# A mixture-of-experts stage on one core: from three orders of pages and units of two blocks to one order by expert and units of four blocks

## The chip, the core and the metric

The program runs on one core of one Trainium2 chip. The core has five engines with instruction streams of their own: TensorE (PE in the rows; its weight loads are PEld), VectorE (DVE), ScalarE (ACT), GpSimd (POOL) and SyncE (SP). SP and ACT issue DMAs from their own streams, and so does POOL for indirect ones; all of them run on the core's 16 DMA engines. The metric is the device time of one execution in microseconds (us), less is better.

## What is computed

Two layers over 32 sequences of 64 tokens, 2048 tokens of 256 values in all (16 tiles of 128 tokens). The last part, which is the one that the change touches, is a mixture of experts. Each token picks 8 of 160 experts:

```
logits = x @ router_w.T + expert_bias[None, :]
top_w, top_idx = top_k(sigmoid(logits), 8)
top_w = top_w / (sum(top_w) + 1e-09) * 2.5
h1 = silu(einsum('th,eih->eti', x, w_gate))          # 256 -> 128
routed = einsum('eti,ehi->th', h1 * combine.T, w_down) # 128 -> 256
return routed + shared, added to x
```

A computation over every expert and every token would be twenty times too much, so the kernel sorts the 16384 pairs of a token and an expert into pages of 64 rows of one expert each, in DRAM. The inputs are heavily skewed: by the reference's own routing, 111 of the 160 experts are chosen at all, and the pairs need 329 pages.

## The kernel before, in words

Everything up to 1075 us (two attention layers, two small networks, the router and the scatter of rows into pages) is the same in both kernels but for a few small table instructions. While the router goes over the 16 tiles, POOL scatters each token's row to 8 places in `xs_d` (L727); a page is opened for an expert when its last one is full.

**The order of pages.** `order_pages` (L746 to L799) sorts the 416 page numbers by a key and writes two tables: `table[0]`, which expert's weights each of the slots needs, and `table[1]`, which page each block reads. The key is the expert, and above it the *epoch* in which the page was opened: `count_pages` marks tiles 0 to 7, 8 to 11 and 12 to 15 as three epochs, which hold 9, 2 and 2 *turns* of 32 pages. There are 32 buffers (slots) for weights, 256 KB each. In an epoch a slot gets as many consecutive pages as there are turns, so a slot whose next page is of the same expert keeps its weights: the number in the table is then over 1000, and a DMA with such a number moves nothing (`skip_entire_dma`). It is issued all the same.

**The loop over doubles.** The function `experts` (L901) goes over 104 *doubles*. A double is two blocks of 128 rows, a block two pages, so a double needs four weight buffers. Per double:

- `rows_sp` and `rows_act` (L956, L964): four fetches of a page (64 rows of 1088 bytes) into the ring `xg`, which holds 16 doubles. Of every eight fetches three are issued by SP and five by ACT, after a read of page numbers into registers (TENSOR_LOAD, L950). ACT issues them six doubles ahead (`AHEAD`).
- `load` (L937): weights of two doubles at a time, eight DMAs on SP, after TensorE has done `down` of the doubles that held the buffers.
- `turn` (L977): four transposes of the rows; DVE copies them from PSUM to `xgT` (L987).
- `up` (L989): eight matmuls (two records each in the trace); ACT applies Silu on the way from PSUM (L1003).
- `flip` (L1005): two transposes of the hidden values; DVE copies them (L1014).
- `down` (L1016): four matmuls (two records each); DVE copies 128x512 results to `y` (L1029), and POOL scatters them to `y_d` with two indirect DMAs (L1033), by the pair numbers that came with the rows.

TensorE's order in an iteration m is down(m-4), flip(m-3), up(m-1), turn(m). In between DVE computes the routing weights (`weigh`, L1036).

**Adding up.** Tile t's 8 x 128 results lie in 1 MB of `y_d`. Since the first epoch's pages are done after 72 doubles, `read_early` (L1078) reads tiles 0 to 7 during doubles 82 to 100, and DVE adds them (`add_early`, L1086, 64 instructions at L1094) between the other work; tiles 8 to 11 are read when two thirds of the rest, or all but the last buffers, are free. After the last double only tiles 12 to 15 are read; DVE adds a tile in eight steps (L1180), or TensorE does it with diagonal matrices of the weights that ACT makes (`spread`, L1056). Then each tile is stored.

## Time and profile before

| | |
|---|---|
| median of 3 runs | 1550.95 us (1546.87 to 1560.17) |
| the profiled execution | 1557.44 us |
| its span, first to last instruction | 1555.3 us |
| mean granted TensorE clock | 0.945 |
| busy, share of the span | PE 86%, DVE 64%, ACT 37%, POOL 35% |
| first copy of results to y (L1029) | 1097.7 us |
| last one | 1524.8 us |

A row of the profile names the engine, the source line, the operation, what it writes and reads, and how often it occurs. Busy time says how long an engine worked; what decides is which wait ends last in a stretch. The chain of waits follows that back from the last instruction. "issue" as a releaser means that the engine waited for nothing that the profile shows, "remote" that the update that ended the wait has no known sender in the records. Matmul records overlap, so start times of groups are a better measure than their busy time.

### The profile page before, as it was taken

Reading aid. Unit: us, or ns where it says so; the run is one execution under the profiler, and the core shown is the slowest. Engines: PE = TensorE matmul, PEld = TensorE weight load, DVE = VectorE, ACT = ScalarE, POOL = GpSimd, SP = SyncE. Lnnn points to the kernel's source line nnn. Section 1 sums busy time; section 2 is a strip of 40 time slices with the busy share of each in tenths; the row PEclk is TensorE's granted clock in tenths of the full one; section 3 lists DMA queues with packets and bytes.
Section 4 is the critical chain, followed back from the end, with each engine's and each line's share of the span. In section 5 each row is a group of like instructions: output and inputs, shape, how many; then the busy total and the mean of one; then the engine's idle time right before and its main releaser. Section 6 shows DMA issues by size and latency. Waiting matters only on the chain. (4 is left out here: it accounts for less than half of the span.)

```text
span 1555.3 us, 34391 instructions
## 1 busy us (share of the span) xinstructions
PE 1333.2 (86%) x11447; PEld 894.9 (58%) x11447; DVE 993.1 (64%) x2798; ACT 573.4 (37%) x1696; POOL 549.0 (35%) x721
## 2 busy tenths in 40 slices
PE   7999999999996899888888888865787787887784
PEld 4666666676664566666656666654455554554453
DVE  3765666666654577888777888664555555554676
ACT  3454444545432655565545565421000000001110
POOL 1101101111000135555545555552344454444453
PEclk9999999999996999999999999987898999989897
DMA  8523132331300011111111110125998886787655
GB/s 249 171 81 108 62 122 76 107 108 62 122 1 27 15 36 64 47 58 47 58 54 63 51 54 33 48 91 181 300 291 252 255 260 213 225 280 231 209 171 209
DMA packets 132798, 198.03 MB, mean 127 GB/s; under 512 B 24165, under 2 KB 91396, under 8 KB 130704
## 3 DMA queue, kind: packets, MB, share of 16 engines
q1 hardware_dynamic: 66672, 110.22, 22.6%
q10 hardware_dynamic: 49824, 50.96, 10.6%
q0 software_dynamic: 16128, 34.67, 6.4%
q8 instruction: 93, 1.52, 0.4%
q14 instruction: 81, 0.66, 0.1%
HBM read 184.59 MB, written 78.25 MB: 169 GB/s over the span
## 5 line engine op out<-in xcount | busy, mean ns | idle before, releaser
L1033 POOL DMA_INDIRECT y_d<-y,xg x208 | 208.8, 1004 | 259.6 <-DVE y L1029 218.0
L1003 ACT ACTIVATE ex<-bank 128x256 f32<-128x256 f32 x104 | 39.9, 383 | 406.7 <-PE bank L998 196.6
L987 DVE COPY ex<-bank 128x512 f32<-128x512 f32 x104 | 71.7, 690 | 173.4 <-remote 93.5
L727 POOL DMA_INDIRECT xs_d<-xw,slot_id x128 | 133.1, 1040 | 35.5 <-issue 31.2
L426 ACT ACTIVATE ex<-bank,nmC 128x256 f32<-128x256 f32 x256 | 119.6, 489 | 8.6 <-DVE nmC L420 8.1
L439 PE MATMUL bank<-ident,ex 128*128 128x128 f32 x512 | 81.0, 283 | 26.8 <-DVE pTC L445 13.3
L439 PEld LDWEIGHTS bank<-ident,ex 128*128 128x128 f32 x512 | 57.5, 142 | 73.5 <-issue 32.5
L983 PE MATMUL bank<-ident,xg 128*128 128x128 f32 x416 | 77.5, 315 | 11.3 <-DMA xg<-xs_d 10.0
L420 DVE TENSOR_REDUCE nmC<-bank 128x2 f32<-128x512 f32 x128 | 81.9, 683 | 7.8 <-PE bank L411 7.8
L1029 DVE COPY y<-bank 128x512 f32<-128x512 f32 x104 | 71.6, 688 | 20.2 <-issue 9.2
L1666 POOL COPY recxB<-recB 128x128 f32<-128x128 f32 x32 | 8.4, 292 | 177.2 <-DVE recB L1661 177.2
L1327 POOL TENSOR_TENSOR stB<-stB,small 128x1 f32<-128x1 f32 x32 | 20.2, 633 | 140.9 <-DVE stB L1324 140.9
L1464 ACT ACTIVATE sm<-sm,nm 128x256 f32<-128x256 f32 x128 | 63.5, 501 | 15.8 <-DVE nm L1456 15.8
L1356 PE MATMUL bank<-cT,wk0a 128*128 128x512 f32 x128 | 63.1, 617 | 7.1 <-DMA wk0b<-in_wk0b 7.1
L983 PEld LDWEIGHTS bank<-ident,xg 128*128 128x128 f32 x416 | 49.1, 154 | 31.6 <-issue 20.9
L219 ACT COPY vvC<-bank 128x512 f32<-128x512 f32 x32 | 17.2, 589 | 118.9 <-PE bank L214 118.9
L1380 PE MATMUL bank<-wv0a,cT 128*128 128x512 f32 x128 | 60.3, 593 | 0.1
L411 PE MATMUL bank<-kTC,qxC 32*128 32x256 f32 x512 | 50.0, 426 | 10.4 <-ACT ex L426 10.0
L479 PE MATMUL bank<-pTC,vvC 128*32 128x128 f32 x1024 | 43.0, 277 | 16.9 <-issue 16.9
L426 ACT ACTIVATION_READ_ACCUMULATOR ex<-bank,nmC 128x1 f32 x256 | 56.7, 221 | 0.0
L998 PE MATMUL bank<-pTC,ex 128*64 128x128 f32 x416 | 31.6, 299 | 25.7 <-issue 14.2
L1010 PE MATMUL bank<-ident,ex 128*128 128x128 f32 x208 | 48.8, 319 | 3.1 <-ACT ex L1003 3.1
(382 smaller groups left out, 3403.5 us busy)
## 6 DMA issues: line engine op xcount, KB each, us to landing
xs_d<-zeros ACTq DMA_DIRECT2D x16, 1768.0 KB, 7.1
pTC<-in_wexp SPq DMA_DIRECT2D x104, 256.0 KB
xg<-xs_d ACTq DMA_DIRECT2D x260, 68.0 KB
cT<-in_ctx SPq DMA_DIRECT2D x32, 512.0 KB, 3.8
wh<-in_wexp SPq DMA_DIRECT2D x52, 256.0 KB
cT<-in_wexp SPq DMA_DIRECT2D x52, 256.0 KB
kTC<-in_wexp SPq DMA_DIRECT2D x52, 256.0 KB
vvC<-in_wexp SPq DMA_DIRECT2D x52, 256.0 KB
```

The source lines that it names most:

```text
L411: last = pe.matmul(bank[hp][:, 256 * b:256 * b + 256], qx[z][rows, m, b, :, :].rearrange("p h t -> p (h t)"), kT[z][rows, m, 256 * b:256 * ...
L420: D.done(i, "dve", dve.tensor_reduce(nm[:, u, :], bank[hp][:, :].rearrange("p (b n) -> p b n", b=2), AX.X, ALU.max, negate=True), f"m{u}")
L426: last = act.activation(ex[:, u, 256 * b:256 * b + 256], bank[hp][:, 256 * b:256 * b + 256], ACT.Exp, bias=nm[:, u, b:b + 1], accum_out=su ...
L439: last = pe.transpose(bk[:, q * P:(q + 1) * P], ex[:, u, q * P:(q + 1) * P], ident[:, :])
L727: pool.indirect_dma_start(out=xs_d, out_offset=bass.IndirectOffsetOnAxis(ap=slot_id[z][:, k:k + 1], axis=0), in_=xw[z][:, k, :], in_offset ...
L983: last = pe.transpose(bk[:, (2 * c + g) * P:(2 * c + g + 1) * P], xg[:, m % FETCHED, g, c * P:(c + 1) * P], ident[:, :])
L987: T.done("dve", dve.tensor_copy(xgT[m % HELD], bk[:, :]))
L1029: D.done("dve", dve.tensor_copy(y[:, n, :, :].rearrange("p g n -> p (g n)"), bk[:, :]))
L1033: pool.indirect_dma_start(out=y_d, out_offset=bass.IndirectOffsetOnAxis(ap=who, axis=0), in_=y[:, n, g, :], in_offset=None, bounds_check=l ...
L1356: pe.matmul(bank[m][:, :], wka[:, m * P:(m + 1) * P], cT[z][:, 0, :], start=True, stop=False)
L1380: pe.matmul(bank[q][:, :], cT[z][:, 0, q * P:(q + 1) * P], wva[:, :], start=True, stop=False)
L1464: last = act.activation(sm[:, j, n, :], sm[:, j, n, :], ACT.Exp, bias=nm[:, h:h + 1], scale=-1.0, accum_out=sums[:, h:h + 1])
```

## The change

There is one order of pages, by expert alone: the epochs, and with them the mark in `count_pages`, are gone. All 13 turns form one grid, and a slot gets 13 consecutive pages. By the routing of the reference this asks for 129 real loads of weights where the three epochs ask for 200; 416 are issued in both. The loop goes over 52 *units* of two doubles (four blocks, eight pages). One ACTIVATE and one copy of 128x512 serve a whole unit in `up` and `flip`. TensorE's order in an iteration is turn(m), flip(m-1), down(m-2), up(m). Per unit SP issues two fetches (before on average three) and ACT six (before five), after one read of eight numbers; ACT issues them two units ahead, behind the ACTIVATE of `up`. The buffers `xgT` stay four doubles deep, `hidden` and `h` two units. `weigh` has 12 steps per tile and ends with unit 48. All reads of `y_d` and all additions stand behind the last unit: 16 tiles of 1 MB into eight buffers, ten tiles added by DVE and six by TensorE (the last one by both, as before), with 48 diagonal matrices made by ACT after the last `down`.

```diff
-AT_ONCE = 2
 PAIRS = TOKENS * TOPK
 TURNS = -(-((PAIRS + EXPERTS * (PAGE - 1)) // PAGE) // SLOTS)
 PAGES = SLOTS * TURNS
-EARLY = 2
-EPOCH_KEYS = 256
-EPOCHS = ((8, 9), (4, 2), (4, 2))
+UNITS = DOUBLES // 2
+AT_SP = 2
 ROWS = PAGES * PAGE
 CHUNKS = -(-PAGES // P)
 PAGE_BITS = 9
...
-            load_weights(nc, a, table, range(EARLY), w, s_w)
+            load_weights(nc, a, load_numbers(nc, mybir.EngineType.SP, table[0], 0, 8), 0, w, s_w)
...
-def load_weights(nc, a, table, doubles, w, s_w):
-
-    sp, first = nc.sync, 4 * doubles[0]
-    _, which = nc.values_load_multi_w_load_instructions(table[0][0:1, first:first + 4 * len(doubles)], engines=[mybir.EngineType.SP])
-    for m in doubles:
-        for k in range(4):
-            sp.dma_start(w[m % DEEP * 4 + k], a["wexp"][bass.ds(which[4 * m + k - first], 1)].rearrange("a p n -> (a p) n"),
-                         bounds_check="skip_entire_dma").then_inc(s_w[m % DEEP], 16)
...
+def load_numbers(nc, engine, words, m, n):
+
+    return nc.values_load_multi_w_load_instructions(words[0:1, 8 * m:8 * m + n], engines=[engine])[1]
...
+def load_weights(nc, a, which, m, w, s_w):
+
+    for k in range(8):
+        nc.sync.dma_start(w[m % DEEP * 8 + k], a["wexp"][bass.ds(which[k], 1)].rearrange("a p n -> (a p) n"),
+                          bounds_check="skip_entire_dma").then_inc(s_w[m % DEEP], 16)
...
-    UP, FLIP, DOWN, AHEAD, WEIGHED = 1, 3, 4, 6, 9
-    FETCHED, RESULTS, HELD = 16, 6, 4
+    FLIP, DOWN, AHEAD, WEIGHED = 1, 2, 2, 12
+    FETCHED, RESULTS, HELD = 16, 6, 2
...
-        whole, partial, half_k = (8, 9, 11, 12, 14), (10, 13, TILES - 1), TOPK // 2
...
+        sums = "ddp" * 5 + "p"
+        diags = [t for t in range(TILES) if sums[t] == "p"]
...
         def load(m):
-            for n in range(m, m + AT_ONCE):
-                D.wait(sp, "pe", n - DEEP)
-            load_weights(nc, a, table, range(m, m + AT_ONCE), w, s_w)
-
...
-        def rows_sp(m):
-            upper = numbers(mybir.EngineType.SP, 0, 2 * m, 3)
+            page = load_numbers(nc, mybir.EngineType.SP, table[1], m, 4)
             room_for(sp, m)
-            for g in range(2):
-                fetch(sp, m, g, 0, upper[g])
-            room_for(sp, m + 1)
-            fetch(sp, m + 1, 0, 0, upper[2])
+            for k in range(AT_SP):
+                fetch(sp, m, k // 2, k % 2, page[k])
+            if m:
+                which = load_numbers(nc, mybir.EngineType.SP, table[0], m, 8)
+                D.wait(sp, "pe", 2 * (m - DEEP) + 1)
+                load_weights(nc, a, which, m, w, s_w)
...
         def rows_act(m):
-            if m % 2 == 0:
-                held["lower"] = numbers(mybir.EngineType.Activation, 1, 2 * m, 4)
-                room_for(act, m)
-                for g in range(2):
-                    fetch(act, m, g, 1, held["lower"][g])
-            else:
-                upper = numbers(mybir.EngineType.Activation, 0, 2 * m + 1, 1)
-                room_for(act, m)
-                for g in range(2):
-                    fetch(act, m, g, 1, held["lower"][2 + g])
-                fetch(act, m, 1, 0, upper[0])
+            page = load_numbers(nc, mybir.EngineType.Activation, table[1], m, 8)
+            room_for(act, m)
+            for k in range(AT_SP, 8):
+                fetch(act, m, k // 2, k % 2, page[k])
 
         def turn(m):
-            bk = bank[m % 2]
-            pe.wait_ge(s_g[m % FETCHED], (m // FETCHED + 1) * 64)
-            T.wait(pe, "dve", m - 2)
-            for c in range(2):
-                for g in range(2):
-                    last = pe.transpose(bk[:, (2 * c + g) * P:(2 * c + g + 1) * P], xg[:, m % FETCHED, g, c * P:(c + 1) * P], ident[:, :])
-            T.done("pe", last)
-            T.wait(dve, "pe", m)
-            U.wait(dve, "pe", m - HELD)
-            T.done("dve", dve.tensor_copy(xgT[m % HELD], bk[:, :]))
+            pe.wait_ge(s_g[m % (FETCHED // 2)], (m // (FETCHED // 2) + 1) * 128)
+            for d in (2 * m, 2 * m + 1):
+                bk = bank[d % 2]
+                T.wait(pe, "dve", d - 2)
+                for c in range(2):
+                    for g in range(2):
+                        last = pe.transpose(bk[:, (2 * c + g) * P:(2 * c + g + 1) * P], xg[:, d % FETCHED, g, c * P:(c + 1) * P], ident[:, :])
+                T.done("pe", last)
+                T.wait(dve, "pe", d)
+                U.wait(dve, "pe", m - HELD)
+                T.done("dve", dve.tensor_copy(xgT[d % 4], bk[:, :]))
...
         def up(m):
             bk = bank[2 + m % 2]
-            pe.wait_ge(s_w[m % DEEP], (m // DEEP + 1) * 64)
-            T.wait(pe, "dve", m)
+            pe.wait_ge(s_w[m % DEEP], (m // DEEP + 1) * 128)
+            T.wait(pe, "dve", 2 * m + 1)
             U.wait(pe, "act", m - 2)
-            for g in range(2):
...
-        def read_early(t):
-            if t == 0:
-                sp.wait_ge(s_wts, 1)
-                landed(sp, EARLY_DOUBLES)
-            if t >= 3:
-                sp.wait_ge(s_added, TOPK * (t - 2))
-            read(sp, t)
...
-        turns_done = [sum(turns for _, turns in EPOCHS[:n + 1]) for n in range(len(EPOCHS))]
-        EARLY_TILES, EARLY_DOUBLES, MIDDLE_DOUBLES = EPOCHS[0][0], DEEP * turns_done[0], DEEP * turns_done[1]
-        when_read = dict(zip((82, 84, 86, 90, 92, 94, 98, 100), range(EARLY_TILES)))
-        ADD_FROM, ADD_EACH, SPREAD_FROM = 83, 3, 78
...
-        rows_sp(0)
-        rows_sp(2)
-        for m in range(EARLY, DOUBLES, AT_ONCE):
+        for m in range(UNITS):
             load(m)
-            if m + 2 < DOUBLES:
-                rows_sp(m + 2)
-            if m in when_read:
-                read_early(when_read[m])
-        for m in range(DOUBLES + DOWN):
-            if m + AHEAD < DOUBLES:
-                rows_act(m + AHEAD)
+        for m in range(UNITS + DOWN):
+            if m < UNITS:
+                turn(m)
+            if FLIP <= m < UNITS + FLIP:
+                flip(m - FLIP)
             if DOWN <= m:
                 down(m - DOWN)
-            if FLIP <= m < DOUBLES + FLIP:
-                flip(m - FLIP)
-            if UP <= m < DOUBLES + UP:
-                up(m - UP)
-            if m < DOUBLES:
-                turn(m)
-                weigh(2 * m)
-                weigh(2 * m + 1)
-            for n in range(ADD_EACH * (m - ADD_FROM), ADD_EACH * (m + 1 - ADD_FROM)):
-                if 0 <= n < TOPK * EARLY_TILES:
-                    add_early(n)
-            if 0 <= m - SPREAD_FROM < len(diagonals):
-                spread(m - SPREAD_FROM)
-
+            if m < UNITS:
+                up(m)
+                if m + AHEAD < UNITS:
+                    rows_act(m + AHEAD)
+                for b in range(4 * m, 4 * m + 4):
+                    weigh(b)
...
-        landed(sp, MIDDLE_DOUBLES)
-        for t in (8, 9):
-            sp.wait_ge(s_added, TOPK * (t - 2))
-            read(sp, t)
-        D.wait(sp, "pe", DOUBLES - DEEP + 1)
-        for t in (10, 11):
-            read(sp, t)
...
         for queue in (sp, act):
-            landed(queue, DOUBLES)
-        read(sp, 12)
-        read(act, 13)
-        read(sp, 14)
-        read(act, TILES - 1, slice(0, half_k))
-        read(act, TILES - 1, slice(half_k, TOPK), s_late)
-        for t in range(6, EARLY_TILES):
-            sp.wait_ge(s_added, TOPK * (t + 1))
-            store(sp, t)
-
-        pe.wait_ge(s_diag, len(diagonals))
-        for n, t in enumerate(partial):
-            bk = bank[n]
+            for n in range(RESULTS):
+                queue.wait_ge(s_y[n], 32 * ((DOUBLES - n - 1) // RESULTS + 1))
+        for t in range(TILES):
+            gone = t - RING
+            if gone >= 0:
+                if sums[gone] == "p":
+                    sp.wait_ge(s_mix, place[gone] + 1)
+                else:
+                    sp.wait_ge(s_sum[place[gone] % 2], (place[gone] // 2 + 1) * TOPK)
+            queue = act if t < RING and t % 2 else sp
+            if t < TILES - 1:
+                queue.dma_start(g[t % RING], mine[t]).then_inc(s_row[t % RING], 16)
+            else:
+                queue.dma_start(g[t % RING][:, 0:TOPK // 2, :], mine[t][:, 0:TOPK // 2, :]).then_inc(s_row[t % RING], 16)
+                queue.dma_start(g[t % RING][:, TOPK // 2:TOPK, :], mine[t][:, TOPK // 2:TOPK, :]).then_inc(s_late, 16)
+        for n in range(len(diag)):
+            spread(n)
...
```

On TensorE, in the middle of the expert loop. L1023 is down, L1010 flip, L998 up, L983 turn; the names in front of `ex` or behind the arrow are the weight buffers. Before:

```order
1006 L983 MATMUL bank<-ident,xg 128x128 x4
1007 L1023 MATMUL bank<-wh,ex 64x256 x4
1008 L1010 MATMUL bank<-ident,ex 128x128 x2
1009 L998 MATMUL bank<-cT,ex 64x128
1010 L998 MATMUL bank<-kTC,ex 64x128
1011 L998 MATMUL bank<-cT,ex 64x128
1012 L998 MATMUL bank<-kTC,ex 64x128 x5
1013 L983 MATMUL bank<-ident,xg 128x128 x4
```

Now, where L950 is turn, L977 flip, L991 down and L965 up:

```order
994 L950 MATMUL bank<-ident,xg 128x128 x8
995 L977 MATMUL bank<-ident,ex 128x128 x4
996 L991 MATMUL bank<-pTC,ex 64x256 x8
997 L965 MATMUL bank<-wf,ex 64x128
998 L965 MATMUL bank<-cT,ex 64x128
999 L965 MATMUL bank<-wf,ex 64x128
1000 L965 MATMUL bank<-cT,ex 64x128 x6
1001 L965 MATMUL bank<-kTC,ex 64x128
```

A group is twice as long, the transposes of both kinds follow each other, and turn, which waits for the fetched rows, stands at the head of the iteration and no longer at its end.

On ACT, in the same loop, fetches (L953) and Silu (L1003) before:

```order
848 L1003 ACTIVATE ex<-bank 128x256
849 L950 TENSOR_LOAD tern
850 L953 ISA
851 L953 DMA xg<-xs_d 64x272
852 L953 ISA
853 L953 DMA xg<-xs_d 64x272
854 L953 ISA
855 L953 DMA xg<-xs_d 64x272
856 L1003 ACTIVATE ex<-bank 128x256
```

Now, from the second fetch of one unit to the Silu (L970) of the next:

```order
810 L924 ISA
811 L924 DMA xg<-xs_d 64x272
812 L924 ISA
813 L924 DMA xg<-xs_d 64x272
814 L924 ISA
815 L924 DMA xg<-xs_d 64x272
816 L924 ISA
817 L924 DMA xg<-xs_d 64x272
818 L924 ISA
819 L924 DMA xg<-xs_d 64x272
820 L970 ACTIVATE ex<-bank 128x512
```

Six fetches stand in a row between two ACTIVATEs where three or two did.

On SP, the last issues of the program before (L1076 reads a tile of results, L1141 stores one):

```order
1339 L1076 DMA spots<-y_d 128x2048
1340 L1076 DMA XN<-y_d 128x2048
1341 L1076 DMA pTC<-y_d 128x2048 x2
1342 L1141 DMA out<-X 128x256 x6
1343 L1076 DMA xg<-y_d 128x2048 x2
1344 L1141 DMA out<-X 128x256 x2
```

Now, behind the last load of weights (L887):

```order
1226 L887 DMA xw<-in_wexp 128x512
1227 L1075 DMA xg<-y_d 128x2048 x2
1228 L1075 DMA ex<-y_d 128x2048
1229 L1075 DMA pTC<-y_d 128x2048
1230 L1075 DMA xg<-y_d 128x2048 x4
1231 L1075 DMA ex<-y_d 128x2048 x2
1232 L1075 DMA pTC<-y_d 128x2048
1233 L1077 DMA pTC<-y_d 128x1024
1234 L1078 DMA pTC<-y_d 128x1024
```

All tiles are now read behind the last unit, eleven of them and the last one's two halves by SP and four by ACT.

## Rows read from the trace of the kernel before

**Rows 1.** Busy time by stretch: us, PE, PEld, DVE, ACT, POOL, PE clock, DMA share, GB/s.
```profile
1075.00:1098.00 23.00, 13.09 (x76) 9.00 (x76) 6.12 (x23) 1.15 (x3) 0.00 (x0) 0.50 0.98 284
1133.00:1400.00 267.00, 215.97 (x1920) 136.62 (x1919) 147.33 (x427) 24.53 (x64) 125.24 (x128) 0.91 0.82 253
1474.00:1526.00 52.00, 44.50 (x394) 28.02 (x394) 40.29 (x83) 6.62 (x19) 29.62 (x30) 0.94 0.59 191
```

**Rows 2.** Line 1029, the copies of results: duration min/median/max ns, first and last start.
```profile
L1029 DVE COPY y<-bank x104: 679/690/692, 1097.7 to 1524.8; 128x512 f32<-128x512 f32 x104
```

**Rows 3.** Groups by line, 1133 to 1400 us: busy, mean ns, idle before.
```profile
L1029 DVE COPY y<-bank 128x512 f32<-128x512 f32 x64 | 44.1, 690 | 12.2 <-issue 6.6 <-PE bank L1023 3.6 <-DVE junk L1043 0.8
```

**Rows 4.** The chain of waits, one double pair: start us, us, what.
```profile
1212.84 1.02 PE bank L1023 x8
1213.86 0.37 PE bank L1010 x2
1214.23 1.02 PE bank L998 x16
1215.26 0.59 PE bank L983 x4
...
1217.22 2.33 issue
```

**Rows 5.** Timeline of that stretch: start, us, engine, line, idle before it and releaser.
```profile
1213.75 3.38 SPq L897 DMA_DIRECT2D wh<-in_wexp  x4
...
1215.19 0.66 PE L983 MATMUL bank<-ident,xg 128*128 128x128 f32 x4
...
1218.70 0.38 ACT L1003 ACTIVATE ex<-bank 128x256 f32<-128x256 f32 x1 [6.03 <-remote]
1218.76 0.69 DVE L987 COPY ex<-bank 128x512 f32<-128x512 f32 x1 [3.68 <-remote]
```

**Rows 6.** Timeline, TensorE's weight loads at the seams between groups.
```profile
1209.96 0.20 PEld L1010 LDWEIGHTS bank<-ident,ex 128*128 128x128 f32 x2 [0.39 <-issue]
...
1212.19 0.42 PEld L983 LDWEIGHTS bank<-ident,xg 128*128 128x128 f32 x4 [0.17 <-issue]
```

**Rows 7.** Waits from 1133 to 1400 us: engine, line, releaser: total us, times, longest.
```profile
ACT ex L1003 <- remote: 80.0, 14, 6.4
DVE ex L987 <- remote: 60.5, 18, 4.1
```

**Rows 8.** Timeline near the end of the loop, where no DMA of SP or ACT is issued.
```profile
1506.86 1.08 PE L1023 MATMUL bank<-pTC,ex 128*64 128x256 f32 x8 [0.77 <-DVE ex L1014]
...
1509.85 1.08 PE L1023 MATMUL bank<-wh,ex 128*64 128x256 f32 x8
```

**Rows 9.** Timeline, fetches issued by ACT and SP: start, us, how many.
```profile
1219.22 1.79 ACTq L953 DMA_DIRECT2D xg<-xs_d  x3
...
1074.97 4.69 SPq L953 DMA_DIRECT2D xg<-xs_d  x6
...
1079.98 1.11 PE L983 MATMUL bank<-ident,xg 128*128 128x128 f32 x4 [9.46 <-DMA xg<-xs_d]
```

**Rows 10.** ACT's copies of 128x512 in another stage, by line.
```profile
L219 ACT COPY vvC<-bank x32: 585/589/593, 483.5 to 983.5; 128x512 f32<-128x512 f32 x32
```

**Rows 11.** The chain of waits, DMA pieces and the end of the program.
```profile
1384.91 7.65 DMA pTC<-in_wexp
...
1427.67 2.63 DMA y_d<-y,xg
...
1528.65 5.55 DMA y_d<-y,xg
...
1534.26 6.93 DMA xg<-y_d
...
1553.13 0.42 DVE X L1190
```

**Rows 12.** Busy time by stretch at the end, columns as in rows 1.
```profile
1534.00:1536.00 2.00, 0.00 (x0) 0.00 (x0) 0.00 (x0) 0.00 (x0) 0.00 (x0) 0.50 0.31 61
1538.00:1540.00 2.00, 0.00 (x0) 0.00 (x0) 0.00 (x0) 0.00 (x0) 0.00 (x0) 0.50 1.05 442
1550.00:1552.00 2.00, 0.00 (x0) 0.00 (x0) 1.89 (x5) 0.00 (x0) 0.00 (x0) 1.00 0.06 17
```

**Rows 13.** Timeline, additions by DVE at the end, and the diagonals' line.
```profile
1525.44 0.48 DVE L1180 SCALAR_TENSOR_TENSOR X<-spots,wts,X 128x256 f32<-128x256 f32 x1
...
1531.77 0.48 DVE L1180 SCALAR_TENSOR_TENSOR X<-pTC,wts,X 128x256 f32<-128x256 f32 x1
...
L1060 ACT ACTIVATE xw<-ident,wts x20: 392/392/393, 1411.1 to 1496.6; 128x128 f32<-128x128 f32 x20
```

220 lines of the change are left out of this document (95 added, 125 removed).

## The prediction

> **What bounds the kernel now.** I read the busy time by stretch first. In the expert loop, 1133 to 1400 us, TensorE is busy 216 of 267 us at a granted clock of 0.91, DVE 147, POOL 125 and ACT 25, and the DMA engines carry 253 GB/s [rows 1]. So TensorE is the fullest engine but stands about a fifth of the time. The copies of results give the pace: 64 in 267 us [rows 3], 8.34 us for two doubles, which is one unit of the new loop. Over the whole loop it is 427.1 us from the first to the last [rows 2], or 51.5 units of 8.29 us. Behind the last copy's start 30.5 us are left, to the end of the span at 1555.3 us.
>
> The chain of waits shows where the 8.3 us go. A double costs TensorE 1.02 + 0.37 + 1.02 + 0.59 = 3.0 us, a pair of them 6.0, and then comes a stretch of 2.33 us that the chain calls issue [rows 4]. The sum is the pace. The timeline of that place tells what the stretch is: `up` ends at 1215.26 and `turn` at about 1215.8, but Silu starts at 1218.70 and DVE's copy to `xgT` at 1218.76, both ended by "remote", while SP issues weights from 1213.75 on for 3.38 us [rows 5]. ACT and DVE so hear of TensorE's work some 3.4 us late, once in a pair: 14 such waits of ACT and 18 of DVE make up the 32 pairs of the stretch [rows 7]. Near the end of the loop, where neither SP nor ACT issues a DMA, two groups of `down` start 3.0 us apart and nothing of it is left [rows 8]. What exactly delays the signal I can't read from the trace; that it goes with a burst of issues I can.
>
> **The change, part by part.** *TensorE's groups.* At the seam between two groups the weight loads stand 0.17 us, and 0.39 us ahead of flip [rows 6]; four seams a double, 0.17 + 0.39 + 0.17 + 0.17 = 0.90, 1.8 us a unit. Groups twice as long have half the seams, and flip behind turn no longer waits for a short predecessor: about 1.0 us is left. A unit takes TensorE 6.0 - 0.8 = 5.2 us. If that alone set the pace, with the stall unchanged at 2.3, it would be 7.5 us.
>
> *ACT.* Silu comes once for a 128x512 result and not twice for 128x256. A copy of that size takes ACT 0.589 us elsewhere [rows 10] against 2 x 0.38 [rows 5]. ACT is not full, so this is worth nothing by itself. What counts is what now stands behind it: six fetches in one row, three take 1.79 us [rows 9], so 3.6 us, and only two units ahead, where six doubles (three units) were the lead before.
>
> *The new ring.* That makes a circle which did not bind before: `up(m)` ends, Silu starts 0.15 us later, 0.59 us, six fetches 3.6 us, the last one's landing (call it L), `turn(m+2)`, and TensorE's unit of 5.2 us to the end of `up(m+2)`. Two units take 5.2 + 0.15 + 0.59 + 3.6 + L = 9.54 + L. For L the trace has two rows: an indirect piece of the same loop takes 2.63 us [rows 11], and the first fetches of the loop, whose issue began at 1074.97 and takes 0.78 us each, let the first transposes begin at 1079.98, about 3.4 us behind the issue of the first two [rows 9]. Without any stall the circle is 6.1 to 6.5 us a unit, already above TensorE's 5.2. But the late signal lies on this circle, at the step from `up` to Silu, and adds its 3.4 us, at most 3.7 (DVE's idle in [rows 5]). With it, L counts as 6.0 to 7.1, and the pace is 7.8 to 8.3 us; if the signal is held only in every other unit, 6.9 to 7.4. I take 6.3, near the lower end, since the issues are spread otherwise (SP two fetches rather than three per unit) and not every unit need meet the burst: (9.54 + 6.3) / 2 = 7.9 us. The last four units have no fetches to wait for; I take them at the 6 us that two doubles cost there [rows 8]. The body is 47.5 x 7.9 + 4 x 6 = 399 us, 28 less than 427.
>
> The Trainium skill says in "DMA: Bandwidth & Descriptors", section "Rules for kernel authors", that a DMA should be issued early and its semaphore waited for late. This speaks against the shorter lead. No row of before shows the loop waiting for fetched rows, so the trace doesn't decide on it; if the lead doesn't matter, TensorE's saving is kept, and if it does, the second rival below comes true.
>
> *Weights.* 71 real loads fewer of 256 KB, 18.6 MB in all. The DMA engines are at a share of 0.82 in the loop [rows 1], and one chain piece of 7.65 us hangs on weights where an epoch begins [rows 11]. I take 0: the stall of every pair is the same where loads are skipped and where they are not, and SP issues 416 in both kernels. At most it gives the 7.65 us and one like it, 15 us; a loss has no row.
>
> *What DVE, ACT and SP no longer do in the loop.* 64 early additions at 0.48 us [rows 13] and twenty diagonals leave DVE and ACT, neither of them full. Ten reads of 1 MB leave the DMA engines. Worth 0, hidden by TensorE's time. Start of the loop: ACT issues 12 fetches ahead of its first Silu and not 20, but SP's come first in both. The small table instructions of `order_pages` lose the epochs and change by -1 to +1 us. I take +1 for both.
>
> *The tail.* Now it has four parts. From the start of the last copy of results to the landing of its scatter: 1524.8 to 1528.65 + 5.55 = 1534.2, 9.4 us [rows 2, 11]. A first stretch of about 2 us with little traffic (61 GB/s) [rows 12]. Then 16 tiles of 1.05 MB, 16.8 MB at the 442 GB/s of 1538 to 1540 us [rows 12], 38 us; since the buffers number eight and half the reads wait for a sum I take 2.55 us a tile, 41. From the last landing at about 1550.1 (traffic is down to 17 GB/s in 1550 to 1552, and DVE runs its five last additions) to 1555.3: 5.2 us [rows 11, 12]. Together 57.6, where 30.5 stand now: +27 us. Under the reads lie DVE's 80 additions: 16 of them start 0.40 us apart in [rows 13], so 32 us, and 48 diagonals on ACT at 0.392 us, 19 us [rows 13], which start at the last `down` already. Both are below 41. If DVE's 32 us were not covered, because the first tile's landing starts them, they would end about 3 us ahead of the last tile: still covered. Bounds of the tail: 38 to 47 us for the reads, +24 to +33.
>
> For the reads the Trainium skill gives a lower ceiling in "DMA: Bandwidth & Descriptors", section "Where 436 GB/s comes from": about 358 GB/s from HBM per core. By it the 16 tiles would take 47 us (an estimate) and the tail would be +33. By that rule the reads alone would cost 6 us more than I take; the trace, with 442 GB/s in the same reads, does not agree.
>
> **The sum** against the profiled execution: 1557.4 - 28 + 27 + 1 = 1557 to 1558. That execution lies 6.5 us above the median of the runs shown, so on the median's scale 1552 us: no change.
>
> **The rivals.** *Faster: the circle doesn't bind.* The held signal meets Silu only in part, L is 4.9 us, and the pace is 7.2 us. For it: SP issues per unit in one burst, so that there may be a stall in less than every unit, and without stalls the circle is 6.1. Body 47.5 x 7.2 + 24 = 366 us, -61; with +28 the kernel is at 1518 us. Chance 0.29.
>
> *Slower, the other side: rows come late.* At the head of every iteration now stands `turn`, and behind it in TensorE's stream flip, down and up, which before had work to do while a fetch was under way. If L is 8.1 us (late signal 3.7, a landing of 4.4 behind POOL's scatters and eight weight loads), the pace is 8.8: body 442, +15, and with +28 it is 1594 us. It decides from a pace of 8.2 on (L of 6.9), where the tail outweighs the body by more than 1%. For it: at the start of the loop the fetches cost TensorE 9.46 us with the DMA engines at 0.98 [rows 1, 9]. Against it: less weight traffic. Chance 0.22.
>
> *The change doesn't speed the loop.* The late signal comes once per burst of weights, and TensorE's 0.8 us a unit turns into a longer wait for it: body 427, only the tail remains, 1578 us. Chance 0.16.
>
> **How the numbers follow.** The forecast holds for paces of 7.6 to 8.2 us, which is within about 1% (15.5 us, what a measurement of this kernel can tell): chance 0.33, its own range 1537 to 1567. Faster by over 1% is the first rival, 0.29; slower is the second and third, 0.38. The range goes from 1516 us (pace 7.2, tail at its lower bound less 2) to 1594 (pace 8.8) and leaves out some 2 in 10.
>
> **What would show it.** The first and last start of the copies to `y`: about 399 us apart, against 427. The last start to the end: 57 us. Waits of TensorE in `turn` for fetched rows, of 1 to 3 us in most units: the circle. If they are absent and ACT's Silu waits for "remote", the late signal alone holds. If `down` groups repeat in less than 7.5 us, the first rival is right. If DVE or ACT ends the tail and not a DMA, the tail was mis-sized. The prediction is wrong as a whole if the late signal comes from the weights' real traffic, since then it goes away with them.

## The result and the profile after

The changed kernel takes 1676.8 us (median), the kernel before 1551.5 in the same comparison: a ratio of 1.081 with an interval of 1.078 to 1.083. I had forecast 1552, no change, with a range up to 1594. It is 125 us slower. One of e16's ten runs was in the slow state (2092 us) and is left out of its time, and of the five versions with a single run the state is unknown.

Three starts and ends say where the time lies. Copies of results to `y`, first and last, in the same form as [rows 2]:

```profile
L997 DVE COPY y<-bank x104: 681/692/693, 1107.4 to 1616.8; 128x512 f32<-128x512 f32 x104
```

| | before | after | difference |
|---|---|---|---|
| start of the span to the first copy | 1097.7 | 1107.4 | +9.7 |
| first to last copy (51.5 units) | 427.1 | 509.4 | +82.3 |
| last copy to the end of the span | 30.5 | 63.0 | +32.5 |
| span | 1555.3 | 1679.8 | +124.5 |

The loop is the loss: 9.89 us a unit and not 8.29. Busy time by stretch, after, columns as in [rows 1], of the loop and of the parts of one unit in it:

```profile
1133.00:1400.00 267.00, 177.21 (x1560) 129.68 (x1560) 112.83 (x276) 16.12 (x27) 101.93 (x104) 0.83 0.48 141
...
1205.70:1206.70 1.00, 0.98 (x4) 0.72 (x4) 0.72 (x2) 0.00 (x0) 0.00 (x0) 0.50 0.02 8
1206.70:1209.40 2.70, 2.70 (x15) 1.56 (x16) 1.30 (x2) 0.00 (x0) 0.00 (x0) 0.57 0.50 147
1209.40:1211.60 2.20, 2.20 (x37) 1.92 (x34) 1.75 (x8) 0.00 (x0) 1.53 (x2) 1.00 0.39 105
```

Nothing in it is full. TensorE is busy 177 of 267 us where it was 216, the DMA engines carry 141 GB/s where they carried 253, and TensorE's granted clock is 0.83 where it was 0.91. The last three lines show why the clock is low: behind its stop TensorE does flip and most of down at 0.50 to 0.57, the level of 1.2 GHz, and has 1.00 (2.4 GHz) only from `up` on. The waits of the loop (engine, line, releaser: total us, times, longest):

```profile
ACT ex L970 <- remote: 258.5, 27, 10.3
...
PEld bank L977 <- ACT ex L970: 67.9, 25, 4.2
PE bank L977 <- ACT ex L970: 62.0, 25, 4.0
...
PE bank L950 <- DMA xg<-xs_d: 23.0, 10, 3.6
```

TensorE's flip (L977) waits 62 us for Silu (L970), 25 times in 26 units, and turn (L950) 23 us for fetched rows. Silu itself waits for "remote" in every one of the 27 units. One unit in the timeline (start, us, engine, line; in brackets the idle time before and its releaser):

```profile
1209.64 1.91 PE L965 MATMUL bank<-pTC,ex 128*64 128x128 f32 x32
1209.76 0.97 POOL L1001 DMA_INDIRECT y_d<-y,xg  x1 [5.88 <-DVE y L997]
...
1211.04 1.03 POOL L1001 DMA_INDIRECT y_d<-y,xg  x1 [0.30 <-issue]
...
1211.49 1.09 PE L950 MATMUL bank<-ident,xg 128*128 128x128 f32 x8
...
1212.37 0.97 POOL L1001 DMA_INDIRECT y_d<-y,xg  x1 [0.31 <-issue]
...
1213.65 0.98 POOL L1001 DMA_INDIRECT y_d<-y,xg  x1 [0.30 <-issue]
...
1215.67 0.60 ACT L970 ACTIVATE ex<-bank 128x512 f32<-128x512 f32 x1 [10.00 <-remote]
1215.79 1.29 DVE L954 COPY ex<-bank 128x512 f32<-128x512 f32 x2 [3.52 <-issue]
...
1216.32 1.12 PE L977 MATMUL bank<-ident,ex 128*128 128x128 f32 x4 [3.75 <-ACT ex L970]
```

`up` (L965) ends at 1211.55, Silu starts at 1215.67, 4.1 us later. `turn` (L950) ends at about 1212.6, DVE's copy starts at 1215.79. Both start 1.0 to 1.2 us behind the end of the last of four scatters (1213.65 + 0.98 = 1214.63). And flip, the next thing TensorE has to do behind turn, stands until Silu is done. From the Silu before, at 1205.07, it is a circle: Silu and the step to flip 0.65 us, flip 1.05, down 2.66, up 2.12, the signal 4.1, together 10.6 us, and 1215.67 - 1205.07 = 10.60. In 20 of the 26 units of the stretch Silu starts 3.7 to 4.5 us behind the end of `up`; in the other six it is 2.6 to 2.7, and such a unit takes about 9.2 us. That mix gives the 9.89.

The trace holds the time at which each semaphore was updated. I compared it with the end of the matmul that carries the update, for all of TensorE's updates in 1133 to 1400 us, by what POOL did when that matmul ended (late: over 0.5 us; "2nd of 4": during the second of four scatters in a row, or in the gap of 0.3 us behind it). The trace lacks some updates; one of the changed kernel's, sent during a first scatter, is left out:

| kernel | POOL idle | 1st of 4 | 2nd of 4 | 3rd of 4 | 4th of 4 or up to 1 us behind it |
|---|---|---|---|---|---|
| after: late, of how many | 0 of 70 | 0 of 11 | 27 of 27 | 26 of 26 | 18 of 21 |
| after: median us late | 0.02 | 0.03 | 4.02 | 2.69 | 1.64 (12 during it), 0.70 (9 behind it) |

A held update comes free 0.98 us (median) behind the end of the last scatter of the row. I had seen the same late updates in the kernel before and had put them beside SP's weight issues. They stand beside POOL's scatters as well, of which I had read only the busy time.

### The profile page after: what moved, and what is told of

It is laid out like the page before. It is cut to its first block and busy times, and to the rows that moved or that the text cites. A ratio compares the mean times of both kernels' runs of the same rounds, so it can differ in the third digit from the quotient of the medians.

```text
span 1679.8 us, 33973 instructions
## 1 busy us (share of the span) xinstructions
PE 1351.1 (80%) x11501; PEld 942.6 (56%) x11501; DVE 982.1 (58%) x2708; ACT 574.9 (34%) x1675; POOL 544.5 (32%) x721
## 5 line engine op out<-in xcount | busy, mean ns | idle before, releaser
L1001 POOL DMA_INDIRECT y_d<-y,xg x208 | 203.9, 980 | 356.3 <-DVE y L997 308.2
L970 ACT ACTIVATE ex<-bank 128x512 f32<-128x512 f32 x52 | 31.1, 597 | 512.7 <-remote 479.3
L954 DVE COPY ex<-bank 128x512 f32<-128x512 f32 x104 | 67.4, 686 | 227.5 <-issue 115.9
L977 PE MATMUL bank<-ident,ex 128*128 128x128 f32 x208 | 51.0, 391 | 121.2 <-ACT ex L970 119.2
L950 PE MATMUL bank<-ident,xg 128*128 128x128 f32 x416 | 60.0, 290 | 67.1 <-DMA xg<-xs_d 51.9
L977 PEld LDWEIGHTS bank<-ident,ex 128*128 128x128 f32 x208 | 33.3, 195 | 132.6 <-ACT ex L970 130.5
L434 PEld LDWEIGHTS bank<-ident,ex 128*128 128x128 f32 x512 | 57.5, 143 | 74.5 <-issue 31.1
L950 PEld LDWEIGHTS bank<-ident,xg 128*128 128x128 f32 x416 | 46.8, 146 | 78.3 <-DMA xg<-xs_d 59.1
```

The costliest lines, as they stand in the source:

```text
L434: last = pe.transpose(bk[:, q * P:(q + 1) * P], ex[:, u, q * P:(q + 1) * P], ident[:, :])
L950: last = pe.transpose(bk[:, (2 * c + g) * P:(2 * c + g + 1) * P], xg[:, d % FETCHED, g, c * P:(c + 1) * P], ident[:, :])
L954: T.done("dve", dve.tensor_copy(xgT[d % 4], bk[:, :]))
L970: U.done("act", act.activation(hidden[m % HELD], bk[:, :], ACT.Silu))
L977: last = pe.transpose(bk[:, g * P:(g + 1) * P], hidden[m % HELD][:, g * P:(g + 1) * P], ident[:, :])
L1001: pool.indirect_dma_start(out=y_d, out_offset=bass.IndirectOffsetOnAxis(ap=who, axis=0), in_=y[:, n, g, :], in_offset=None, bounds_check=l ...
```

## The experiments

All times come from runs beside the kernel before on the same chip. "Pace" is first to last copy of results over 51.5 units. The lines quoted are of 1133 to 1400 us unless said otherwise.

| run | first copy | pace | last copy to end | ratio to before, interval |
|---|---|---|---|---|
| before | 1097.7 | 8.29 | 30.5 | 1 |
| after | 1107.4 | 9.89 | 63.0 | 1.081 (1.078 to 1.083) |
| e1 flip later | 1109.9 | 9.21 | 60.2 | 1.058 (1.054 to 1.061) |
| e2 rows earlier | 1098.8 | 9.90 | 59.4 | 1.075 (1.071 to 1.079) |
| e3 no weight issues | 1105.2 | 8.49 | 62.6 | 1.031 (1.024 to 1.038) |
| e4 deep order | 1112.1 | 8.30 | 58.6 | 1.028 (1.024 to 1.033) |
| e5 scatters later | 1109.2 | 8.58 | 62.5 | 1.035 (1.029 to 1.041) |
| e6 no scatters | 1117.1 | 6.99 | 52.7 | 1531 us, one run |
| e7 no fetches | 1118.3 | 9.94 | 57.5 | 1689 us, one run |
| e8 scatters alone | 1113.5 | 8.05 | 56.1 | 1585 us, one run |
| e9 before, longer distances | 1108.6 | 8.52 | 26.4 | 1.009 (1.006 to 1.013) |
| e10 before, no scatters | 1101.7 | 6.96 | 22.2 | 1484 us, one run |
| e11 half the scatters | 1114.7 | 7.80 | 56.9 | 1575 us, one run |
| e12 deep order, fetches by ACT | 1113.5 | 7.59 | 57.2 | 0.998 (0.995 to 1.002) |
| e13 scatters split | 1104.5 | 8.40 | 59.8 | 1.036 (1.033 to 1.040) |
| e14 before, fetches by ACT | 1106.4 | 8.03 | 30.7 | 0.999 (0.996 to 1.002) |
| e15 as e12, three units ahead | 1114.0 | 7.35 | 60.7 | 1.002 (1.000 to 1.004) |
| e16 epochs, early reads, deep loop | 1110.9 | 8.05 | 31.9 | 0.994 (0.991 to 0.997) |

**Which circle: e1 and e2.** e1:

```diff
-    FLIP, DOWN, AHEAD, WEIGHED = 1, 2, 2, 12
+    FLIP, DOWN, AHEAD, WEIGHED = 2, 2, 2, 12
-            if m < UNITS:
-                turn(m)
             if FLIP <= m < UNITS + FLIP:
                 flip(m - FLIP)
+            if m < UNITS:
+                turn(m)
```

> The changed kernel with flip one unit later: in an iteration TensorE does flip(m-2), turn(m), down(m-2), up(m). In its own profile a unit takes 9.9 us and ACT hears of up some 4 us late in each unit, with only turn (1.1 us) between up(m-1) and flip(m-1). Theory A (that gap is what the unit pays: the circle up, late signal, Silu, flip, down): the wait of flip for Silu goes from 2.4 us a unit to under 0.3, and the pace falls to 8.3 to 9.0, where turn's signal or the fetched rows end the wait; 1610 to 1640 us. Theory B (the fetched rows, two units ahead, set the pace; flip's wait is only where it shows): the pace stays 9.9 and the time within 1% of 1677 us. Theory C (the longer groups themselves are slow, by TensorE's clock): no change either, with a granted clock of still about 0.83.

e2:

```diff
-    FLIP, DOWN, AHEAD, WEIGHED = 1, 2, 2, 12
+    FLIP, DOWN, AHEAD, WEIGHED = 1, 2, 3, 12
```

> The changed kernel with ACT's fetches three units ahead and not two, nothing else. Theory A (flip waits for Silu): in the loop the waits of turn for fetched rows, 1.0 us a unit, go over into longer waits of flip for Silu; the pace stays at 9.6 to 9.9, and only the start of the loop gains some 5 to 10 us; 1655 to 1677 us. Theory B (the lead of two units is the cause): pace 7.9 or less, 1575 us or less.

e1 took 1642 us, pace 9.21. The wait of flip for Silu went, but its place was taken at once by the next one; the waits of e1 (L991 is down, L981 the copy of flip's result, L950 turn):

```profile
ACT ex L970 <- remote: 256.3, 29, 11.4
...
PEld bank L991 <- DVE ex L981: 47.5, 25, 3.4
...
PE bank L950 <- DMA xg<-xs_d: 28.6, 13, 5.0
```

Half of A's prediction: the direction holds, the size does not, since flip's own signal to DVE is now the held one. e2 took 1669 us and kept 9.90. With the rows a unit earlier TensorE's wait for them is gone from the list and flip waits 88 us for Silu instead of 62. The only gain is the start, 8.6 us. So the circle that I had forecast, through ACT's fetches, does not set the pace. The circle through flip does.

**What delays the signal: e3, e5 to e8, e11.** e3 leaves the weight issues out.

```diff
-            if m:
+            if 0 < m < DEEP:
                 which = load_numbers(nc, mybir.EngineType.SP, table[0], m, 8)
...
-            pe.wait_ge(s_w[m % DEEP], (m // DEEP + 1) * 128)
+            pe.wait_ge(s_w[m % DEEP], 128)
```

> Leaves out every issue of weights behind the first four units (384 of 416 DMAs of SP, with their register loads); TensorE computes with the weights of the first four units. If the burst of SP's weight issues is what delays TensorE's signal to ACT and DVE: the wait of Silu for remote loses its 4 us, the pace falls to 6.2 to 6.8 us, and the kernel takes some 1500 us. If the scatters of POOL or ACT's own fetches delay it: the signal stays 4 us late and the pace 9.5 or more.

Pace 8.49, 1599 us, between the two answers. Silu still waited 201 us for "remote", and 86 of 181 updates of TensorE came over 0.7 us late. So the burst of weights, which I had named in the prediction as the suspect, is not needed for a late signal. It does lengthen the hold: Silu starts 2.8 us behind the end of `up` in the median, and 4.0 with the weight issues. Issues and the traffic of 129 real loads go together here, so e3 doesn't tell which of the two it is.

e5 keeps everything and adds a wait to POOL:

```diff
                 D.wait(pool, "dve", d)
+                T.wait(pool, "dve", min(2 * (m + 3) + 1, DOUBLES - 1))
```

> The changed kernel with one wait more: POOL starts the four scatters of unit m only when DVE has done the second copy of turn(m+3), that is behind Silu of up(m+2) and not during it. Nothing else. In the profiles so far a late signal of TensorE comes free some 1.0 us behind the end of the last of POOL's four scatters (median 0.98 us in the changed kernel, 0.99 us without weight issues). Theory D (scatters in a row hold TensorE's signals): Silu and the copy to xgT hear of up and turn within 0.7 us, the wait of flip for Silu goes, and the pace falls from 9.9 to 6.8 to 8.0 us; 1520 to 1600 us. Rival E (the issues of SP and ACT hold them, and POOL's scatters only happen at the same time): pace stays 9.9, or gets worse because the buffers of y come free later; 1670 us or more.

One wait more, and the kernel takes 1613 us where before ran at 1558 beside it: a ratio of 1.035 and not 1.081, pace 8.58. Theory D's direction came true, its size didn't. The scatters did not leave the signal of `up` alone: in all 30 units of the stretch Silu still starts over 0.7 us behind it, 3.2 in the median. But TensorE's flip now waits 6 us in all for Silu and not 62, while turn waits 43 us for rows and not 23.

e6 leaves the scatters out. With them go both POOL's issues and their traffic to `y_d`, so the run can't tell which of these holds a signal:

```diff
                 for g in range(2):
-                    who = xg[:, d % FETCHED, g, DIM:DIM + 1].bitcast(U32)
-                    pool.indirect_dma_start(out=y_d, out_offset=bass.IndirectOffsetOnAxis(ap=who, axis=0), in_=y[:, n, g, :],
-                                            in_offset=None, bounds_check=last_pair, oob_is_err=False).then_inc(s_y[n], 16)
+                    pool.memset(still[:, 2 * d + g:2 * d + g + 1], 0.0).then_inc(s_y[n], 16)
```

> Leaves out the 208 scatters of results (POOL writes one word each instead, so that the same waits pass); zeros are written to y_d in the first stage so that the end has something to read. Theory D: no signal of TensorE is late in the loop, the pace falls to 6.0 to 7.0 us. Rival E: signals stay late and the pace is 9 or more. If the traffic of the scatters were the cause, the fetches would come sooner but Silu would still hear late.

Waits of e6 (L971 is Silu, L951 turn):

```profile
ACT ex L971 <- PE bank L966: 248.5, 37, 11.4
...
PE bank L951 <- DMA xg<-xs_d: 57.0, 19, 5.4
```

"remote" is gone from the waits: Silu's waits all end with TensorE's `up`. Of 223 updates of TensorE none was over 0.03 us late. The pace is 6.99: many units take 5.1 us, most of those between them 7 to 12. What is left are waits of turn for rows, 57 us in 267: here, with the signals on time, the circle through ACT's fetches shows itself. I had computed 6.1 to 6.5 us for it without stalls.

e7 and e8 leave out fetches, e8 also the weight issues (both still write zeros to `y_d` in the first stage, like e6):

```diff
-            for k in range(AT_SP):
+            for k in range(AT_SP if m < FETCHED // 2 else 0):
...
-            for k in range(AT_SP, 8):
+            for k in range(AT_SP, 8 if m < FETCHED // 2 else 0):
```

> Leaves out the fetches behind the first eight units (SP and ACT still read their numbers and wait as before); the scatters and the weights stay. Theory D: late signals stay, tied to the ends of the scatters; the row circle is gone, the pace is 9.0 to 9.9. Rival E, where ACT's six fetches hold the signals: the pace falls to 6.5 to 7.5.

> Leaves out the fetches behind the first eight units and the weight issues behind the first four: in the loop only POOL issues DMAs. Theory D in its plain form (four scatters in a row hold the signals by themselves): late signals stay at 3 to 4 us in each unit and the pace is 9 or more. Theory D+E (it takes scatters and issues of another queue together, as the quiet end of the loop of the kernel before hints): no late signals, pace 6.0 to 6.8.

e7: pace 9.94, as slow as with fetches, the updates free 1.04 us behind the last scatter. e8: pace 8.05, and with POOL as the only engine that issues DMAs still 90 of 190 updates over 0.7 us late, free 0.96 us behind the end of a scatter in the median. Neither SP nor ACT is needed for the hold. That the pace fell below 9 in e8 goes against D's number there. Without SP's issues the late time is shorter (median 1.8 us for the second of four, against 4.0) though the scatters are as many, and in 10 of 32 units Silu hears of `up` in time. So the scatters are the cause without which nothing is late, and SP's weight issues, or their traffic, make it last longer: e7 against e8 is 1.9 us a unit, after against e3 1.4.

e11 leaves out every second scatter, with the waits scaled to match:

```diff
-                for g in range(2):
+                for g in range(1):
                     who = xg[:, d % FETCHED, g, DIM:DIM + 1].bitcast(U32)
```

> The changed kernel with the second scatter of each double left out (two per unit, not four; half the results are not stored). If the late time grows with the length of the row of scatters: the signal of up comes 1 to 2 us late and not 4, and the pace lies between 7.0 (no scatters) and 9.9 (four): 7.3 to 8.2. If one scatter is enough to hold everything for a fixed time: pace 9.5 or more.

Pace 7.80. Timeline of e11:

```profile
1206.04 0.98 POOL L1001 DMA_INDIRECT y_d<-y,xg  x1 [0.30 <-issue]
...
1207.87 0.60 ACT L970 ACTIVATE ex<-bank 128x512 f32<-128x512 f32 x1 [5.84 <-PE bank L965]
```

The row has two scatters and ends at 1207.02, Silu starts 0.85 us behind it. During the second scatter of a row 39 of 39 updates were late, by 1.4 us in the median. No scatters 6.99, two 7.80, four 9.89: the length of the row counts. e13 was meant to show this with all four kept:

```diff
                 D.wait(pool, "dve", d)
+                if d % 2:
+                    T.wait(pool, "dve", min(2 * (m + 3) + 1, DOUBLES - 1))
```

> The changed kernel with the four scatters of a unit in two pairs: the first pair goes when the results are there, the second only behind DVE's second copy of turn(m+3), where the test with all four moved put them (pace 8.6, 1613 us). If the length of the row is what counts: the signal of up is late by 1.0 to 1.8 us as with half the scatters (which gave 7.8), none of TensorE's signals by over 2.5, and the pace is 7.8 to 8.6; 1570 to 1615 us. If any scatter in that place holds the signals until the last one of the unit: pace 9.9, 1677 us.

It gave 8.40 and 1607 us, inside the range of the first theory, but it doesn't prove it: in its trace the second pair of one unit is followed at once by the first pair of the next, and the rows still have four scatters. It repeats e5.

**What the old order had: e4, e9.** e4:

```diff
-    FLIP, DOWN, AHEAD, WEIGHED = 1, 2, 2, 12
+    FLIP, DOWN, AHEAD, WEIGHED = 3, 3, 4, 12
...
+            if FLIP <= m < UNITS + FLIP:
+                flip(m - FLIP)
             if m < UNITS:
                 turn(m)
-            if FLIP <= m < UNITS + FLIP:
-                flip(m - FLIP)
+            if 1 <= m < UNITS + 1:
+                up(m - 1)
+                if m + AHEAD - 1 < UNITS:
+                    rows_act(m + AHEAD - 1)
             if DOWN <= m:
                 down(m - DOWN)
-            if m < UNITS:
-                up(m)
-                if m + AHEAD < UNITS:
-                    rows_act(m + AHEAD)
```

> Units of four blocks and one order of pages as changed, but with the distances of before between the steps: TensorE does flip(m-3), turn(m), up(m-1), down(m-3), and ACT fetches four units ahead. Theory A (the short distances between steps turn a late signal into a wait, which the old order covered): no wait of flip for Silu, pace 6.5 to 8.0 us, time 1500 to 1580 us. Theory C (the groups of four blocks are slow in themselves): pace stays over 9 us, over 1630 us.

1596 us, 81 us faster than the changed kernel with the same units, weights, fetches and scatters. It missed the lower pace that I had hoped for and landed at 8.30, the pace of before. So the loss of the loop, 82 us, is the order's. Not all of that is the covering of a late signal, since in e4 the signal itself is late less often: Silu hears of `up` in time in 14 of 31 units and 0.7 us late in the median. The clean case of a covered signal is e12 and e15 below. e9 asks whether still longer ones help the kernel before:

```diff
-    UP, FLIP, DOWN, AHEAD, WEIGHED = 1, 3, 4, 6, 9
+    UP, FLIP, DOWN, AHEAD, WEIGHED = 2, 4, 6, 6, 9
```

> The kernel before with longer distances only: up of double m-2, flip of m-4, down of m-6 in iteration m (before: m-1, m-3, m-4). Same instructions, same scatters, same fetches. Its late signals (behind POOL's scatters) then have one more double of 3 us of TensorE's work to hide in. If uncovered late signals are what the 8.3 us of a pair consist of beside 6.0 us of work, the pace falls to 6.5 to 7.5 us a pair, the drain at the end costs some 6 us, and the kernel takes 1470 to 1520 us. If the pace of before is set by issues (SP's eight weights and three fetches in a pair), it stays at 8.3 and the time at 1550 to 1557.

They don't: 1.009, pace 8.52, against both 6.5 to 7.5 and 8.3. In 1133 to 1400 us POOL's scatters stood in 34 rows of two and 15 of four before; in e9 it is 12 of two and 25 of four. The rows grew, and the wait of Silu for "remote" grew from 80 to 142 us. That the longer distance let the results of two doubles come together is my reading, not tested. My "same scatters" was wrong in what matters.

e10 is the kernel before without its scatters (the same edit as e6):

> The kernel before without its 208 scatters (one word written each instead; zeros are written to y_d in the first stage). If scatters are the whole cause of late signals there too: none late, and the pace falls from 8.3 to 6.0 to 6.6 us a pair (3.0 us a double is TensorE's own work). If before is bound by SP's issues: 7.5 or more.

No update of 303 was late by over 0.03 us, and the pace fell to 6.96. It was to be 6.0 to 6.6; two thirds of its units take 5.7 to 6.6 us, but nine of 51 take 8.3 to 11.8, and TensorE waits at times for weights (L999 is `up`):

```profile
PEld bank L999 <- DMA pTC<-in_wexp: 7.6, 7, 1.9
PEld bank L999 <- DMA cT<-in_wexp: 6.6, 5, 2.3
```

So the scatters, with their traffic and the held signals, cost the kernel before 1.3 us a pair, some 70 us: an upper bound of what the held signals cost there.

**What is left: e12, e14, e15, e16.** The chain of e4 ran for long stretches through SP, whose weight issues take 0.7 us each while POOL scatters. e12 is e4 with all eight fetches given to ACT:

```diff
-AT_SP = 2
+AT_SP = 0
...
-            page = load_numbers(nc, mybir.EngineType.SP, table[1], m, 4)
-            room_for(sp, m)
-            for k in range(AT_SP):
-                fetch(sp, m, k // 2, k % 2, page[k])
```

> As the deep order (pace 8.3, 1596 us), with all eight fetches of a unit issued by ACT and none by SP. In the deep order's chain of waits SP's weight issues, 0.7 us each during scatters, and its two fetches behind them carry the loop. If SP's queue is what bounds it: pace 6.8 to 7.6, time 1520 to 1560. If late signals still bind: pace 8.0 or more, 1585 or more.

> The deep order with ACT's eight fetches (pace 7.6, first copy of results at 1113.5, 1557 us), with a lead of three units and not four. The first Silu stands behind 24 fetches and not 32, 5 us less; the loop keeps 7.6 if the lead of three is enough; 1550 to 1555 us. If fetched rows come late with three units: pace over 8.0, over 1575 us.

e12: pace 7.59, 1557 us, ratio 0.998. e15 (lead of three units): pace 7.35, ratio 1.002, and its start was no earlier. Compared with e4, 37 us came out of the loop by taking two fetches a unit from SP, and 49 in e15, whose lead is another too. Here the late signal is really covered: in e12 Silu starts 3.0 us behind the end of `up` in the median, in e15 2.7, and TensorE's flip hardly waits for it. With a loop 48 us shorter than before's, e15 is no faster: the start costs 16 us, the end 30. What is still in its loop (L993 copies results, L987 is down, L973 flip):

```profile
DVE y L993 <- PE bank L987: 111.0, 68, 4.4
...
PEld bank L987 <- issue: 64.4, 72, 1.5
...
PEld bank L973 <- ACT ex L966: 3.1, 8, 0.4
```

The last line reads 67.9 us in the changed kernel. The second line is new: inside `down` TensorE's weight loads stand up to 1.5 us with no releaser in the trace, 64 us of 267. In e6, without scatters, the same line reads 13.2 us with at most 0.3. I have not tested what they wait for.

e14 does to the kernel before what e12 did to e4:

```diff
         def rows_act(m):
+            if m % 2 == 0:
+                held["upper"] = numbers(mybir.EngineType.Activation, 0, 2 * m, 4)
+                held["lower"] = numbers(mybir.EngineType.Activation, 1, 2 * m, 4)
+            room_for(act, m)
+            for g in range(2):
+                fetch(act, m, g, 0, held["upper"][m % 2 * 2 + g])
+                fetch(act, m, g, 1, held["lower"][m % 2 * 2 + g])
...
-        rows_sp(0)
-        rows_sp(2)
```

> The kernel before with all eight fetches of a pair of doubles issued by ACT, none by SP; six doubles ahead as before. If SP's queue (eight weight issues and three fetches in 8.3 us, slower during scatters) delays the loop: the pace falls from 8.3 to 7.3 to 7.9 us a pair and the time to 1505 to 1540 us, less some us at the start, since ACT has 24 or more fetches ahead of its first Silu. If only the held signals bind it: pace 8.3, 1550 to 1565 us.

Pace 8.03, between the two answers: 14 us less in the loop, 9 more at the start, ratio 0.999. SP's fetches are worth no more than that in the kernel before.

e16 puts the loop of e15 into the kernel before, with its three epochs and its early reads:

```diff
-        for m in range(EARLY, DOUBLES, AT_ONCE):
+        for m in range(AHEAD):
+            rows(act, ACTE, m, (1,))
+            rows(sp, SPE, m, (0,))
+        for m in range(1, DOUBLES // 2):
             load(m)
...
-        ADD_FROM, ADD_EACH, SPREAD_FROM = 83, 3, 78
+        ADD_FROM, ADD_EACH, SPREAD_FROM = 42, 3, 39
```

> The kernel before (three epochs, reads and additions of tiles 0 to 9 in the loop) with the loop of units in the deep order: flip(m-3), turn(m), up(m-1), down(m-3), ACT fetches all rows three units ahead, SP helps only with the first three units. If the loop's gain and the early reads are independent: pace 7.3 to 7.7 us a unit (before 8.3), the end as before (about 31 us behind the last copy), the start some 10 us later; 1500 to 1530 us. If the real weight loads of the epochs (200 and not 129) and the reads in the loop take the gain back: pace 8.0 or more, 1545 to 1570 us.

It has the lowest ratio of all versions, 0.994 (0.991 to 0.997): 1552 us where before ran 1560 beside it. The interval touches that of e12, so the gain is small. The end is as before (31.9 us), the loop gained 13 us and not 50. With the epochs' traffic (263 GB/s against e15's 190) the pace is 8.05 where e15 had 7.35. So the one order by expert and the reads out of the loop do go with a faster loop where the order covers the held signals: about 0.7 us a unit, 36 us, a little more than the 29 us that reading late costs at the end. Which of the two gives it was not taken apart.

## Why the prediction was wrong

- **What bounds the kernel before.** "ACT and DVE so hear of TensorE's work some 3.4 us late" was right, and so was 6.0 + 2.3. I wrote that it goes with a burst of issues and named SP's; e6, e8 and e10 show that nothing is late without POOL's scatters and that SP's issues are not needed, and e3 that SP's weight issues make the hold longer. The rows of SP and of POOL lay side by side in the trace, and I read only SP's. Near the loop's end, where I saw nothing late, POOL scatters in rows of four all the same:

```profile
1508.02 1.13 POOL L1033 DMA_INDIRECT y_d<-y,xg  x1 [0.31 <-issue]
1509.57 0.38 ACT L1003 ACTIVATE ex<-bank 128x256 f32<-128x256 f32 x1 [3.20 <-PE bank L998]
1509.71 0.97 POOL L1033 DMA_INDIRECT y_d<-y,xg  x1 [0.55 <-DVE y L1029]
```

`up` ended at 1509.33, behind the second scatter of the row, and Silu started 0.24 us later. So the scatters are needed for the hold, but they don't always make one; what else it takes stays open.

- **TensorE's groups, 5.2 us a unit.** Turn, flip, down and up take 1.09 + 1.05 + 2.66 + 2.12 = 6.9 us in the changed kernel, at a granted clock of 0.50 to 0.57 in flip and most of down. The 5.2 holds only for a TensorE that doesn't stop: e6, without scatters, has units of 5.1 us, and in e15 (clock 0.97 in the loop) a flip starts at 1313.55 and the next down at 1316.80, 3.25 us, which with a down of 2.04 from [rows 4] is 5.3. The term was right for a loop that this order doesn't allow; the stop costs its own length and then the clock.
- **The new ring, the step that failed.** "The late signal lies on this circle" and "that makes a circle which did not bind before" named the fetch circle, and I computed 7.9 for it. There was a shorter circle that I did not draw, though the order that I quoted shows it: flip(m-1) stands behind turn(m), and needs Silu(m-1), whose `up` ended only one turn (1.1 us) earlier. It lasts one unit and not two, so the whole late time falls on every unit: 4.1 + 0.65 + 1.05 + 2.66 + 2.12 = 10.6. I had even booked this place as a gain ("flip behind turn no longer waits for a short predecessor"). In the kernel before flip(m-3) had two doubles between `up` and itself. e1 and e2 show it, and so does e15, where the same late signal with over a unit of TensorE's work behind it makes flip wait 3 us in all and not 68.
- **The length of the hold.** I took 3.4 to 3.7 us from the kernel before. It is 4.1, and the row gives it: four scatters are 4 x 0.98 + 3 x 0.30 = 4.8 us, the hold ends 1.0 us behind them, and `up` ends 1.8 us behind the start of the row (1211.55 - 1209.76).
- **Weights worth 0.** No run takes the 71 loads alone. But e3, without any weight issue or load behind the first four units, is 1.4 us a unit faster than the changed kernel, and e15 is 0.7 us a unit faster than e16, which has the epochs' loads and the early reads. So issues and traffic have a price that "0" left out; how the saved loads share in it stays open.
- **The tail, +27.** It is +32.5. From the last copy to the last scatter's landing 9.2 us (9.4 forecast), from there to the last tile's landing 44 (43). The end was mis-sized: 9.7 us and not 5.2, since behind the last landing TensorE still did 24 matmuls of sums (7 us of it). The chain's last pieces, after (start, us, what):

```profile
1657.05 13.05 DMA pTC<-y_d
1670.10 0.04 issue
1670.14 5.23 PE bank L1090 x16
1675.37 0.43 PE bank L1086 x2
1675.80 1.74 PE bank L1090 x8
```

- The reads ran at 420 GB/s from 1640 to 1660 us, below [rows 12]'s 442. The Trainium skill gives about 358 GB/s as what binds such reads, half of 716 for two cores, in "DMA: Bandwidth & Descriptors", section "Where 436 GB/s comes from". With one core running, the trace doesn't agree with that section here either.
- **The start, +1.** It is +9.7. e2's start of 1098.8 shows where it comes from: the rows of unit 2 were asked for only behind the first Silu. The Trainium skill's rule to issue a DMA early and wait late ("DMA: Bandwidth & Descriptors", section "Rules for kernel authors") agrees with the start, and not with the loop, where e2 changed nothing.
- **The rivals.** "Rows come late" (1594) had the sign, not the mechanism: waits for rows were 1.0 us a unit in the changed kernel and went over into waits for Silu in e2. "The change doesn't speed the loop" (1578) was nearest in its words, TensorE's saving turning into a longer wait for the late signal; it lacked that a wait can grow beyond what it was.

## What to carry to other kernels

When an order of steps is rewritten, go through every pair of steps in which one engine waits for another and compare how much work of the waiting engine lies between them before and now; a signal of `up` that came 4 us late with one turn (1.1 us) of TensorE's work behind it made a unit of 10.6 us, and one that came 2.7 us late with more than a unit of work behind it (e15) was hardly waited for. Draw the shortest circle first, and count the drop of TensorE's clock behind each stop. And before a late signal is put down to one neighbour, take away each neighbour in turn: here one run without scatters would have named what the rows of before had left open.

## What the runs showed of the hardware

- While POOL issues indirect scatters in a row (0.98 us each, 0.30 apart), TensorE's semaphore updates reach ACT and DVE only about 1.0 us behind the end of the last one: in the changed kernel 71 of 74 that were sent from the second scatter on came late, up to 4.4 us, none of 81 sent earlier or with POOL idle; none of 223 and of 303 in the two kernels without scatters. Updates sent during the first scatter of a row pass. Whether the issue of a scatter or its traffic holds them no run separates.
- The hold is not everywhere. In the middle stage of the kernel before, 600 to 1000 us, POOL scatters rows into pages in rows of up to five, and of 169 of TensorE's updates sent during or within 1 us behind them one was late. In the kernel before, 1506 to 1519 us, two rows of four scatters went by in 13 us, and none of the 11 updates on record from the second scatter on was over 0.3 us late. And in the deep order the hold often begins only with the third scatter: of the updates on record from the second one, 28 of 41 in e15 and 23 of 37 in e12 were on time. What differs I did not test; this stays open.
- While POOL scatters, SP's issues of weights start about 0.7 us apart (median in the loop of the kernel before; 0.3 where POOL does not scatter), and inside `down` TensorE's weight loads stand up to 1.5 us (64 us of 267 in e15, 13 with 0.3 at most in e6).
